# Expert weights split in place, a one-difference token mix and written-out routed blocks in a fused decoder layer

**Profiler page.** One profiled execution on the slowest core, in us unless ns is written; L12 is line 12 of the kernel. 1 busy time (PEld: TensorE's weight loads), 2 busy tenths in 40 slices (PEclk: granted clock), 3 DMA queues, 4 the chain that ended last, 5 costly groups with the idle time before them and its releaser, 6 DMA issues.

```text
span 648.8 us, 12761 instructions
## 1 busy us (share of the span) xinstructions
PE 572.7 (88%) x3815; PEld 452.8 (70%) x3816; DVE 421.5 (65%) x821; ACT 379.5 (58%) x646; POOL 180.8 (28%) x257
## 2 busy tenths in 40 slices
PE   0689878899999999999989968996989999999981
PEld 0478667788888888888978857854656666666661
DVE  3553685989789788878798787743445444545440
ACT  4687878988778888796694655422323232333320
POOL 3211333421361216310233201501222223322232
PEclk9989987999999999999999979999999999999995
DMA  6999621342244443184659989639767877777762
GB/s 223 401 410 364 257 94 34 124 131 86 88 133 145 153 141 128 56 295 174 198 159 307 383 209 316 258 86 174 114 112 124 117 120 112 121 114 120 120 104 34
DMA packets 126016, 110.92 MB, mean 171 GB/s; under 512 B 95504, under 2 KB 108688, under 8 KB 125584
## 3 DMA queue, kind: packets, MB, share of 16 engines
q1 hardware_dynamic: 118816, 100.85, 53.8%
q0 software_dynamic: 7152, 9.44, 8.8%
HBM read 45.19 MB, written 45.09 MB: 139 GB/s over the span
## 4 chain that ended last, share of the span: by engine, by line
PE 51%; DMA 24%; issue 8%; DVE 5%; ACT 5%; SPq 3%; POOL 2%; POOLq 1%; ACTq 0%; DVEq 0%
DMA out<-m_y,m_to 20%; PE psum L1212 13%; PE psum L1117 13%; PE psum L1110 12%; PE psum L1238 6%; PE psum L1104 2%; DMA xs<-xrow 2%; PE psum L1246 2%; PE psum L1248 2%; PE psum L1247 2%; DMA m_hT<-m_parts 1%; SPq L255 1%; PE psum L1186 1%; DMA xin<-x 1%; SPq L316 1%
## 5 line engine op out<-in xcount | busy, mean ns | idle before, releaser
L1212 PE MATMUL psum<-xs,Ws 128*128 128x256 f16 x960 | 114.5, 275 | 11.3 <-DMA xs<-xrow 6.3
L1212 PEld LDWEIGHTS psum<-xs,Ws 128*128 128x128 f16 x960 | 94.3, 99 | 25.9 <-issue 7.4
L481 POOL DMA_INDIRECT out<-m_y,m_to x39 | 60.7, 1556 | 165.9 <-DMA out<-m_y,m_to 115.8
L1246 PE MATMUL psum<-W,m_x 128*128 x234 | 80.5, 344 | 10.7 <-issue 10.3
L1247 PE MATMUL psum<-W,m_x 128*128 x234 | 80.4, 344 | 0.0
L1248 PE MATMUL psum<-W,m_x 128*128 x234 | 80.4, 344 | 0.0
L1024 DVE TENSOR_TENSOR m_h<-m_sg,psum 128x512 f32<-128x512 f32 x39 | 26.8, 688 | 63.3 <-PE psum L1248 60.6
L1110 PE MATMUL psum<-c_mk_,aw_c 128*128 128x256 f32 x256 | 60.5, 382 | 1.7 <-DVE g_h L992 0.8
L1117 PE MATMUL psum<-aw_c,c_st_ 128*128 128x256 f32 x256 | 59.7, 388 | 0.7 <-ACT c_st_ L580 0.7
L670 ACT ACTIVATE m_sg<-psum 128x512 f32<-128x512 f32 x39 | 23.3, 597 | 63.2 <-PE psum L1248 63.2
L1246 PE MATMUL psum<-W,m_hT 128*128 x195 | 53.6, 275 | 5.7 <-DMA m_hT<-m_parts 5.6
(11 more groups left out here) (213 smaller groups left out, 1201.7 us busy)
## 6 DMA issues: line engine op xcount, KB each, us to landing
raw<-expert_w SPq DMA_DIRECT2D x40, 480.0 KB, 4.1
rows<-zeros SPq DMA_DIRECT2D x32, 544.0 KB, 10.7
pairs<-pair SPq DMA_DIRECT2D x32, 480.0 KB, 4.8
W<-pairs SPq DMA_DIRECT2D x7, 1920.0 KB
xin<-x SPq DMA_DIRECT2D x8, 256.0 KB, 3.3
xres<-x SPq DMA_DIRECT2D x8, 256.0 KB, 3.4
ctxin<-ctx SPq DMA_DIRECT2D x8, 256.0 KB, 3.0
out<-x SPq DMA_DIRECT2D x8, 256.0 KB, 2.0
```

Source lines behind the costliest of these rows:

```text
L481: g.indirect_dma_start(out=out, out_offset=bass.IndirectOffsetOnAxis(ap=M["to"][at6][:], axis=0), in_=M["y"][at6 % 3][:], in_offset=None, ...
L1212: last = pe.matmul(ps[:, m * TOK:(m + 1) * TOK], Ws[:, s, part, at:at + P], x_part[c], start=(c == 0 and part == 0 and x_part is high), st ...
L1246: pe.matmul(ps, x_of(0, c), w_of(0, c), start=(c == 0), stop=False)
```

**Old kernel.**

| what | before |
|---|---|
| time, median of 3 runs | 653.54 us |
| lowest and highest of the three | 647.7 and 655.24 us |
| span of the profiled execution | 648.8 us |
| TensorE matmul busy | 572.7 us (88%) |
| VectorE, ScalarE, GpSimd busy | 421.5, 379.5, 180.8 us |
| chain that ended last: PE, DMA, issue | 51%, 24%, 8% |
| of it the DMA out<-m_y,m_to | 20% |
| HBM read and written | 45.19 and 45.09 MB |

**Task.**

```python
# time mix
h = layer_norm(x); hh = shift_by_one_token(h)
k = (h * mk + hh * (1 - mk)) @ Wk.T      # v and r alike, with mv and mr
x = x + sigmoid(r) * wkv(k, v) @ Wo.T
# channel mix
h = layer_norm(x); hh = shift_by_one_token(h)
kk = (h * cmk + hh * (1 - cmk)) @ Wkey.T
x = x + sigmoid((h * cmr + hh * (1 - cmr)) @ Wcr.T) * (silu(kk) @ Wval.T)
# ... a second wkv, a scan over time with ctx
# experts: top 2 of 8 by sigmoid(logits), weights made to sum to 1
out = sum_e comb[:, e] * (silu(x @ wg[e].T) * (x @ wu[e].T)) @ wd[e].T
out = out + sum_s (silu(x @ sg[s].T) * (x @ su[s].T)) @ sd[s].T
```

**Patch.** The DRAM tensor `pairs`, its stores and the loads from it are gone. The pieces of the 2 shared and the first 5 routed experts (28 pieces) are split straight into `Ws` and `W`, those of routed experts once the tile beneath is done with. The other 12 pieces are loaded after the shared experts have ended, into `Ws`, which is free then, and split two to a block in the first six routed blocks. The waits for whole weights become a wait of each block for its own expert's pieces.

The token mix no longer takes two scaled copies of h for each of its 5 mixes from ScalarE and adds them on VectorE. ScalarE writes h once, VectorE takes d = h(t) - h(t-1), and each mix is d * share + h(t-1) on VectorE.

TensorE's 36 looped blocks are written out; VectorE's and ScalarE's first 9 are. The loops of the others stay. The order of the operations on all engines is new, and so is the bank of PSUM that each takes.

```diff
-            def load_raw(j):
-                def step(p):
-                    after(sp, S["p_lo"][(j + 2) % PIECES], p + (j >= 2))
-                    sp.dma_start(raw[j % 2][:], expert_w[p * PIECES + j]).then_inc(S["raw_in"][j], 16)
-                return step
-            def store_pair(j):
...
-                        sp.dma_start(pairs_dram[:, :, at:at + SPLIT], pair[j % 2][:]).then_inc(S["pair_out"][j], 16)
+            def load_raw(n):
+                if n < EARLY_PIECES:
+                    after(sp, S["p_lo"], n - 1)
+                    sp.dma_start(raw_of(n), expert_w[n]).then_inc(S["raw_in"][n % 2], 16)
+                else:
+                    sp.wait_ge(S["p_lo"], n - PIECES + 1)
+                    sp.wait_ge(S["e_down"], ITEMS * E_STEPS)
+                    sp.dma_start(raw_of(n), expert_w[n]).then_inc(S["late_in"][n % PIECES], 16)
...
-            def load_weights(e):
...
-                sp.dma_start(W[:, e], pairs_dram[:, :, e * EXPERT_COLS:(e + 1) * EXPERT_COLS]).then_inc(S["b_weights"][0], 16)
-            def load_last_expert(part):
...
+            for n in range(EARLY_PIECES, EARLY_PIECES + PIECES):
+                load_raw(n)
+            for b in range(AT_START):
                 load_x(b + 2, (b + 2) % UNROLL)
-                load_last_expert(b)
                 turn_h(b, b % 2)
+                for n in range(EARLY_PIECES + 2 * b + 2, EARLY_PIECES + 2 * b + 4):
+                    if EARLY_PIECES + PIECES <= n < ALL_PIECES:
+                        load_raw(n)
...
-            def parts(now, late, src, name, ready):
...
+            def turned_h(h, src, ln, ready):
                 for c in range(HC):
+                    last = act_fn(h[:, c, :, 1:T1], src[:, c * TOK:(c + 1) * TOK].rearrange("p (n t) -> p n t", n=NS), ACT.Identity,
+                                  bias=V[ln + "_b"][c], scale=V[ln + "_g"][c])
                 last.then_inc(ready, 1)
...
+                e = n // PIECES - E_S
+                if 0 <= e < over_t:
+                    act.wait_ge(S["t_x1"], ITEMS)
+                elif over_t <= e < over_c:
+                    act.wait_ge(S["c_x2"], ITEMS)
+                elif e >= over_c:
+                    act.wait_ge(S["d_xf"], ITEMS)
+                    act.wait_ge(S["d_x3"], ITEMS)
+                act_fn(split_of(n, 0), raw_of(n), ACT.Identity).then_inc(S["p_hi"], 1)
...
-            def mix(now, late, ready):
...
+            def step_of_h(d, h, ready):
+                v.tensor_tensor(d[:].rearrange("p c n t -> p (c n) t"), h[:, :, :, 1:T1].rearrange("p c n t -> p (c n) t"),
+                                h[:, :, :, 0:T].rearrange("p c n t -> p (c n) t"), ALU.subtract).then_inc(ready, 1)
+            def mix(dst, d, h, share, ready):
+                for c in range(HC):
+                    last = v.scalar_tensor_tensor(dst[:, c, :].rearrange("p (n t) -> p n t", n=NS), d[:, c], V[share][c], h[:, c, :, 0:T], ALU.mult, ALU.add)
+                last.then_inc(ready, 1)
+            def p_lo(n):
+                dve.wait_ge(S["p_hi"], n + 1)
+                v.tensor_tensor(split_of(n, 1), raw_of(n), split_of(n, 0), ALU.subtract).then_inc(S["p_lo"], 1)
...
+            for b in range(AT_START):
                 gate(b, b % 2)
...
                 h_low(b, b % 2)
+                for n in range(EARLY_PIECES + 2 * b, min(EARLY_PIECES + 2 * b + 2, ALL_PIECES)):
+                    p_lo(n)
...
+            def gate_up(b, k, expert, entries=()):
+                e, w = expert
+                pe.wait_ge(S["p_lo"], e * PIECES + (E_S + 1) * PIECES)
...
-            with pe.Fori(0, late) as group:
-                group_of_blocks(group)
...
+            for b in range(GROUPS_FROM, BLOCKS):
+                w |= dict(zip(entries_of(b), gate_up(b, b % 2, w[b], entries_of(b))))
+                down(b - 2, b % 2, w.pop(b - 2))
```

More of the change, by code:

```diff
@@ L52 @@
 GROUPS = BLOCKS // UNROLL
[L53 to L62 removed]
+EARLY = E_S + 5
@@ new lines @@
+EARLY_PIECES = EARLY * PIECES
+ALL_PIECES = E_ALL * PIECES
+UNUSED = 12288
+AT_START = GROUPS_FROM + UNROLL
+ROUTES = ITEMS // 2
+BANK = dict(t_k=(0, 1, 1, 0, 3, 0, 1, 0), t_v=(1, 0, 2, 1, 0, 1, 3, 1), t_r=(0, 0, 1, 0, 0, 0, 0, 2),
+            c_kk0=(1, 1, 3, 1, 3, 3, 0, 1), c_kk1=(0, 0, 1, 3, 3, 2, 2, 3), c_cr=(0, 0, 1, 3, 1, 0, 3, 3),
+            c_kk2=(1, 2, 0, 1, 2, 3, 0, 0), c_kk3=(0, 1, 1, 3, 0, 2, 2, 3), d_lg=(1, 0, 3, 0, 3, 2, 0, 0),
+            e_g0=(1, 3, 1, 1, 2, 2, 1, 0), e_u0=(2, 2, 1, 3, 1, 3, 1, 2), e_g1=(0, 2, 2, 2, 1, 0, 0, 2),
+            e_g2=(0, 0, 3, 0, 2, 3, 3, 0), e_g3=(1, 3, 1, 2, 3, 2, 2, 2), e_u1=(3, 0, 0, 0, 3, 2, 1, 1),
+            e_g4=(1, 0, 3, 0, 3, 3, 0, 0), e_u2=(3, 3, 2, 1, 0, 2, 3, 3), e_u3=(0, 1, 0, 3, 1, 0, 1, 1),
+            e_u4=(1, 2, 2, 3, 0, 1, 2, 2), r_prefix=(3, 0, 1, 0))
@@ L84, in build @@
             S[n] = [held.enter_context(nc.semaphore(f"{n}{k}")) for k in range(2)]
-        for n in PER_PIECE:
-            S[n] = [held.enter_context(nc.semaphore(f"{n}{j}")) for j in range(PIECES)]
-        pairs_dram = nc.dram_tensor("pairs", [P, 2, E_R * EXPERT_COLS], F16).ap()
+        S["raw_in"] = [held.enter_context(nc.semaphore(f"raw_in{k}")) for k in range(2)]
+        S["late_in"] = [held.enter_context(nc.semaphore(f"late_in{j}")) for j in range(PIECES)]
         rows = nc.dram_tensor("rows", [E_R * CAPACITY, ROW], F16).ap()
@@ L145, in build @@
             raw = [sb(staging, f"raw{j}", [P, SPLIT]) for j in range(2)]
-            pair = [sb(staging, f"pair{j}", [P, 2, SPLIT], F16) for j in range(2)]
+            D0 = dict(dl=sb(staging, "d_dlt", [P, 2, SEQS, T]), kT=sb(staging, "d_kTt", seqs1), w_row=sb(staging, "d_w_row", seqs1))
             staged = before_staging - nc.sbuf_bytes_remaining
@@ L164, in build @@
                 st=p1("t_st", [P, NS, 6]), mv=p1("t_mvt", [P, NS, 2]), r=p1("t_rr", [P, 7, NS]),
-                xn=p1("t_xnt", tokmaj), hn=p1("t_hnt", tokmaj), **{"late" + n: p1("t_late" + n, padded) for n in "kvr"},
+                xn=p1("t_xnt", tokmaj), hn=p1("t_hnt", tokmaj), h=p1("t_ht", padded), d=p1("t_dt", padded_off),
                 mixv=p1("t_mv_", chan), mixr=p1("t_mr_", chan), mixk=p1("t_mk_", chan), th=p1("t_th", chan),
@@ L174, in build @@
                 st=p1("c_st", [P, NS, 6]), mv=p1("c_mvt", [P, NS, 2]), r=p1("c_rr", [P, 3, NS]),
-                xs=p1("c_xst", tokmaj), hn=p1("c_hnt", tokmaj), **{"late" + n: p1("c_late" + n, padded) for n in "kr"},
+                xs=p1("c_xst", tokmaj), hn=p1("c_hnt", tokmaj), h=p1("c_ht", padded), d=p1("c_dt", padded_off),
                 mixk=p1("c_mk_", chan), mixr=p1("c_mr_", chan),
@@ L216, in build, with raw_of, split_of @@
         E_STEPS = len(CHUNKS) // 2
-        MIXES = ["tm_mk", "tm_mv", "tm_mr", "cm_mk", "cm_mr"]
+        late_raw = [Ws[:].bitcast(F32).rearrange("p s a n -> p (s a n)")[:, j * SPLIT:(j + 1) * SPLIT] for j in range(PIECES)]
+        def raw_of(n):
+            return raw[n % 2][:] if n < EARLY_PIECES else late_raw[n % PIECES]
+        def split_of(n, part):
+            p, j = divmod(n, PIECES)
+            return Ws[:, p, part, j * SPLIT:(j + 1) * SPLIT] if p < E_S else W[:, p - E_S, part, j * SPLIT:(j + 1) * SPLIT]
         def after(eng, sem, i, per=1):
@@ L336, in first_x @@
                 sp.wait_ge(S["zeroed"], 16 * E_R * ROUTES)
-                for j in range(PIECES):
-                    sp.wait_ge(S["p_lo"][j], E_ALL)
-                    sp.wait_ge(S["pair_out"][j], 16 * E_R)
+                sp.wait_ge(S["p_lo"], EARLY_PIECES)
+                sp.wait_ge(S["d_xf"], ITEMS)
+                sp.wait_ge(S["d_x3"], ITEMS)
                 load_x(0, 0)
                 load_x(1, 1)
-            load_consts(); load_raw(1)(0); load_x_item(0); load_router(); load_attention(0); load_raw(3)(0); load_x_item(1)
@@ L365, in _ @@
-            load_raw(2)(9); store_pair(0)(9); store_base(6); store_pair(3)(9); store_pair(2)(9); first_x(); store_base(7)
-            for b in range(GROUPS_FROM):
+            load_x_item(0); load_residual_x(0); load_ctx(0); load_consts(); load_attention(0); load_attention(1)
+            load_router(); load_raw(0); load_raw(1); load_attention(2); zero_rows(7)(0); zero_rows(1)(0); zero_rows(0)(0)
+            zero_rows(3)(0); zero_rows(2)(0); zero_rows(5)(0); zero_rows(4)(0); zero_rows(6)(0); load_x_item(1)
@@ L369, in _ @@
                 turn_h(b, b % 2)
-            with sp.Fori(0, GROUPS - 1) as group:
+                for n in range(EARLY_PIECES + 2 * b + 2, EARLY_PIECES + 2 * b + 4):
+                    if EARLY_PIECES + PIECES <= n < ALL_PIECES:
+                        load_raw(n)
+            with sp.Fori(1, GROUPS - 1) as group:
                 for k in range(UNROLL):
@@ L482, in add_to_out @@
                                      in_=M["y"][at6 % 3][:], in_offset=None, compute_op=ALU.add).then_inc(S["acc_out"], 16)
-            t_rs(0); t_rs2(0); constants(); t_rs(1); t_rs2(1); c_rs(0); c_rs(1); t_rs(2); t_rs2(2); d_rs(0); t_rs(3); t_rs2(3)
```

(144 more changed lines are left out.)

268 lines of the change are left out of this document (111 added, 157 removed).

**Outcome.** Slower: a run takes 1.4% more time than it did.

| what | before | after |
|---|---|---|
| time, median | 653.75 us (4 runs) | 662.3 us (4 runs) |
| lowest and highest | 647.7 and 655.24 us | 658.11 and 664.13 us |
| span of the profiled execution | 648.8 us | 656.3 us |
| VectorE, ScalarE busy | 421.5, 379.5 us | 443.2, 333.8 us |
| HBM read and written | 45.19 and 45.09 MB | 29.46 and 29.36 MB |

The changed kernel is slower: the ratio is 1.0144, with a 95% interval from 1.0075 to 1.0213. In the two profiled executions the span grows by 7.5 us; 3.6 us are there at the first routed matmul, and the rest comes between the first add and the last (197.60 us before, 201.25 us after). The profiled execution after belongs to the fastest of its four runs, so the traces show rather less than the medians do.

What follows compares the result with a forecast made beforehand. TensorE was taken to limit the items for most of the time up to about 427 us, and the chain of indirect adds the routed part. 653.5 - 12 (4 start, 8 stretch) - 4 (first steps) = 637 us, range 618 to 657.

Steps and rivals of the forecast that it cites:

- TensorE is the limit in the middle and the mix's time is worth nothing there: Items, up to about 427 us: TensorE busy all 50 us from 200 to 250, so ScalarE work removed gains nothing.
- Some 4 us from an earlier start: Start of the items: TensorE idles 12.0 us for GpSimd's constants, now first in GpSimd's order; some 4 us gained.
- Some 8 us from the stretch around 350 to 400 us: End of the items: TensorE busy 42.82 us, DMA 91%; removing the weights' stores and loads gains 8 us.
- The wait of 6.3 us for the turned input: TensorE's wait for the shared experts' turned input, placed in the 350 to 400 us stretch expected to gain 8 us.
- VectorE's added time costs nothing: Items, where TensorE is the limit for most of the time: time added to VectorE is worth nothing there.
- the chain of indirect adds takes 5.06 us a step and the change leaves it alone: Routed part, 484.19 to 641.13 us: 31 steps, each add waiting for the last, 5.06 us each, untouched.
- the first seven steps get 4 us shorter: First routed steps, 40.66 us: at 5.06 each they would give 5 us; 4 counted because of the 12 late pieces.
- The strongest way to the other side, about 665 us by the late pieces: Late pieces lengthen the first six blocks 3 us each; new order cancels DMA gain. Slower by over 1%: chance 0.17.
- issue waits fall away when the loop is written out: Routed blocks: TensorE's 10.3 us of issue waits, partly at the loop's turns, fall away mostly without effect.

**Why the prediction was wrong.**

It said 637 us, a gain of 16; measured were 662.3 us, a loss of 8.6 (ratio 1.0144). Of the 16 us, 12 were to come before the routed blocks and 4 in the first of them; in the profiled executions the first routed matmul came 3.6 us later instead, and the time from the first indirect add to the last grew by 3.65 us. The main causes of the slower time are two, and together they make up all of it. The loads of the 12 late weight pieces hold up the routed blocks, whose own transfers need the same DMA engines: without the pieces the kernel took 655.9 us, and with their splits kept and the loads gone 655.0 us. And the splits of 20 other pieces, which now must wait for their final place, fill VectorE while the last items pass: with these cut to 64 columns of 960 it took 657.5 us. With both out it took 651.0 us, 0.4% under the kernel before. These are kernels that leave work out; they locate the cost and are no better versions.

- **That TensorE is the limit in the middle and the mix's time is worth nothing there**: right for the changed order. From 100 to 300 us TensorE was busy for 198.34 us before and 196.92 after, although ScalarE's work in that stretch fell from 166.94 to 136.24 us.
- **Some 4 us from an earlier start**: wrong. The first transpose came at 9.10 us instead of 12.00, but TensorE then waited for the normalised second stage (4.9 us once). Within the first 100 us it was busy for 67.02 us, against 67.12 before, and at a lower granted clock (0.90 against 0.94). An earlier first instruction is no gain until it is still there at the end of the stretch.
- **Some 8 us from the stretch around 350 to 400 us, because its DMA engines were 91% busy**: wrong, and this is the step that failed at the root. The share fell to 38% and TensorE idled more, not less (39.89 us busy instead of 42.82). Two busy rows that lie side by side were read as cause and effect. The wait of 6.3 us for the turned input did go, but TensorE then waited for the last item's chain through VectorE: 7.2 us for one tile. Even with most of VectorE's splits there cut, 4.8 us of this wait stayed and the first routed matmul came at 427.33 us, against 427.65 before.
- **That VectorE's added time costs nothing**: this was said of the middle, and at the end of the items no price was put on it; there it failed. In-place splitting forces 20 splits of 1.15 us behind the end of the time mix (307.8 us), where the last items have little else to give TensorE. VectorE was busy for 86.92 us of the 95 from 300 to 395, and with these splits cut the kernel was 4.8 us faster. The Trainium skill says in "Perfetto Trace Analysis", section "Optimization Strategies", that when the matmul engine idles one should work on the engines that block the critical path; the trace agrees: 13.75 us off VectorE in that window gave TensorE 4.37 us more work.
- **That the chain of indirect adds takes 5.06 us a step and the change leaves it alone**: right for 31 of 38 steps, which took 5.10 us each.
- **That the first seven steps get 4 us shorter**: wrong, they grew from 40.66 to 43.25 us. The 12 loads of 480 KB were named, but not priced against a DMA share that was 79% in those blocks already. It rose to 101% in the stretch from 430 to 480 us.
- **The strongest way to the other side, about 665 us by the late pieces**: the place was right and the mechanism in part; that the time came out near is in part luck, as the splits in the last items, 4.8 us of the loss, are not in it, and the first seven steps grew by 0.4 us each and not by 3. It had the late pieces hold ScalarE, VectorE and SyncE's queue. The work of their splits cost nothing that could be measured; what costs is the loads. They did hold ScalarE, which waited 9.5 us in nine waits for them to land, and through it VectorE. They also cost where they hold neither: moved to blocks 9 to 20, with each load three blocks ahead of its split, they left ScalarE no such wait, yet those steps took 6.38 us, against 4.97 behind them, and the kernel took 662.8 us. How the 6 to 7 us divide between shared DMA engines, held engines and SyncE's queue stays open.
- **That issue waits fall away when the loop is written out**: they did not fall; 12.1 us in 12 waits, against 10.3 in 9. No run tried this part alone.

On the DMA engines, the Trainium skill says in "DMA: Bandwidth & Descriptors", section "Issuing engines are not separate DMA queues", that transfers from all issuing engines run on the same 16 DMA engines and interleave. The trace agrees: SyncE's loads stretched the steps of GpSimd's adds from 5.3 us (without the loads) to 6.2 us in the first seven.

**What to carry to other kernels.**

Before traffic is taken out of a stretch, ask what the idle engine there waits for last; a high DMA share beside an idle TensorE is not yet a wait. Before traffic is moved into a stretch, look at the DMA share there, not at the bytes: 119 GB/s of turning and indirect adding had left a fifth of the engines' time, and each 480 KB load cost about 0.5 us (an estimate: 6.4 us for 12). Work that an in-order engine does on a late load should stand well behind the load, or the engine stands still: ScalarE lost 9.5 us here. And a round trip through a staging buffer also buys freedom of time: without it, work that fitted anywhere must wait for its place, which here came free in the stretch with the least slack.

**What the runs showed of the hardware.**

With VectorE's splits of the 20 pieces cut to 64 columns, TensorE reached the routed blocks 3.9 us earlier, but in the profiled execution the first add came only 0.66 us earlier (446.69 us). TensorE's timeline of that run shows an idle of 3.50 us and slower matmuls behind it:

```profile
432.96 0.38 PE L1224 MATMUL psum<-W,m_x 128*128 x1
...
437.49 0.60 PE L1222 MATMUL psum<-W,m_x 128*128 x1 [3.50 <-issue]
437.89 0.63 PE L1223 MATMUL psum<-W,m_x 128*128 x1
438.31 0.64 PE L1224 MATMUL psum<-W,m_x 128*128 x1
```

The windows of the same run before and in that stretch:

```profile
430.00:437.00 7.00, 3.99 (x25) 2.18 (x23) 5.51 (x12) 4.32 (x8) 0.00 (x0) 0.96 1.18 252
437.50:442.50 5.00, 5.00 (x12) 1.77 (x13) 2.45 (x3) 1.75 (x3) 0.00 (x0) 0.50 0.72 127
```

The granted clock was 0.50 from 437.5 to 442.5 us, the lower of the two levels (1.2 GHz of 2.4), behind an idle of 3.50 us in which the DMA share stood at 1.18; in the changed kernel an idle of 3.08 us at the same place was not followed by this (granted clock 1.00 from 430 to 480 us). In the slow stretch the matmuls start 0.40 to 0.43 us apart instead of 0.22, so a wait there can cost more than its own length. These are two kernels with one traced execution each; what decides between the two cases is not shown.
